# The up projection of sequences three to eight in seven products of quarters

**Profiler page.** One profiled execution on the slowest core, in us unless ns is written; L12 is line 12 of the kernel. 1 busy time (PEld: TensorE's weight loads), 2 busy tenths in 40 slices (PEclk: granted clock), 3 DMA queues, 4 the chain that ended last, 5 costly groups with the idle time before them and its releaser, 6 DMA issues.

```text
span 825.4 us, 11505 instructions
## 1 busy us (share of the span) xinstructions
PE 818.3 (99%) x3630; PEld 674.4 (82%) x3630; DVE 572.8 (69%) x1067; ACT 320.5 (39%) x601; POOL 145.3 (18%) x162
## 2 busy tenths in 40 slices
PE   8999999999999999999999999999999999999998
PEld 6788888888888888888888888888888888888886
DVE  7965776689685685957859578695686856776423
ACT  5575333543443333433424335143341432424332
POOL 2468003002030020400203002130021201121000
PEclk9999999999999999999999999999999999999999
DMA  8377517463136632265223662346512555114511
GB/s 283 103 268 264 208 56 289 122 220 105 52 116 193 176 104 96 98 190 174 78 102 116 189 168 61 102 140 191 168 48 89 185 170 165 51 64 130 145 32 52
DMA packets 62716, 114.78 MB, mean 139 GB/s; under 512 B 7904, under 2 KB 8032, under 8 KB 62688
## 3 DMA queue, kind: packets, MB, share of 16 engines
q1 hardware_dynamic: 62688, 114.43, 43.8%
HBM read 97.60 MB, written 16.81 MB: 139 GB/s over the span
## 4 chain that ended last, share of the span: by engine, by line
PE 97%; DVE 2%; DMA 0%; SPq 0%; ACT 0%; issue 0%
PE bank L1350 14%; PE bank L1351 14%; PE bank L1364 14%; PE bank L1365 14%; PE bank L1233 8%; PE bank L1232 8%; PE bank L1231 8%; PE bank L1288 5%; PE bank L1290 5%; PE bank L1289 5%; PE bank L1372 1%; DVE win_lo L899 1%; PE bank L1245 0%; DMA res<-in_w_in 0%; PE bank L1238 0%; DVE zt_lo L892 0%
## 5 line engine op out<-in xcount | busy, mean ns | idle before, releaser
L1350 PE MATMUL bank<-zt_hi,up_ring 128*128 128x512 f32 x480 | 187.7, 391 | 0.0
L1351 PE MATMUL bank<-zt_lo,up_ring 128*128 128x512 f32 x480 | 186.9, 389 | 0.0
L1042 DVE TENSOR_TENSOR hid_lo<-full,hid_hi 128x512 fp32r<-128x512 f32 x128 | 94.4, 742 | 124.8 <-ACT hid_hi L713 124.5
L712 ACT ACTIVATE full<-bank,uscale_c 128x512 f32<-128x512 f32 x128 | 88.1, 688 | 230.5 <-PE bank L1351 230.1
L1364 PE MATMUL bank<-down_ring,hid_hi 128*128 128x512 f32 x416 | 161.9, 389 | 0.0
L1365 PE MATMUL bank<-down_ring,hid_lo 128*128 128x512 f32 x416 | 161.9, 389 | 0.0
L1351 PEld LDWEIGHTS bank<-zt_lo,up_ring 128*128 128x128 f32 x480 | 90.1, 188 | 18.5
L1350 PEld LDWEIGHTS bank<-zt_hi,up_ring 128*128 128x128 f32 x480 | 90.1, 188 | 18.5
L699 ACT ACTIVATE junk<-kvb 128x512 bf16<-128x512 f32 x64 | 40.4, 631 | 164.0 <-DVE kvb L922 134.7
L1364 PEld LDWEIGHTS bank<-down_ring,hid_hi 128*128 128x128 f32 x416 | 78.1, 188 | 17.0 <-DVE hid_lo L1042 0.8
L1365 PEld LDWEIGHTS bank<-down_ring,hid_lo 128*128 128x128 f32 x416 | 78.1, 188 | 16.0
(11 more groups left out here) (190 smaller groups left out, 1441.5 us busy)
## 6 DMA issues: line engine op xcount, KB each, us to landing
up_ring<-up_store SPq DMA_DIRECT2D x108, 256.0 KB, 2.6
down_ring<-down_store SPq DMA_DIRECT2D x96, 256.0 KB, 2.6
res<-in_x SPq DMA_DIRECT2D x8, 1024.0 KB, 5.4
out<-res SPq DMA_DIRECT2D x32, 256.0 KB, 2.0
xz<-in_x_cols SPq DMA_DIRECT2D x6, 1024.0 KB, 5.5
xz<-in_up SPq DMA_DIRECT2D x16, 256.0 KB, 3.9
xz<-in_down SPq DMA_DIRECT2D x14, 256.0 KB, 4.4
kvb<-in_x SPq DMA_DIRECT2D x14, 256.0 KB, 3.5
```

Source lines behind the costliest of these rows:

```text
L712: nc.scalar.activation(full[:, c % FULL_SLOTS, :], bank[:], ACT.Relu, scale=uscale_c[:, c:c + 1])
L1042: nc.vector.tensor_tensor(hid_lo[:, c % HID_SLOTS, :], full[:, c % FULL_SLOTS, :], hid_hi[:, c % HID_SLOTS, :].bitcast(F32), ALU.subtract) ...
L1350: mm(bank[:], sign[:, k, :], zt_hi[:, k, :], start=(k == 0), stop=False)
L1351: last = mm(bank[:], sign[:, k, :], zt_lo[:, k, :], start=False, stop=(k == K - 1))
```

**Starting point.**

| what | value |
|---|---|
| median of three runs | 825.64 us |
| time of the profiled execution | 827.16 us |
| its span | 825.4 us |
| TensorE matmul busy | 818.3 us, 99% of the span |
| VectorE busy | 572.8 us, 69% |
| ScalarE busy | 320.5 us, 39% |
| GpSimd busy | 145.3 us, 18% |
| chain that ended last | 97% TensorE, 2% VectorE |
| DMA queue of the kernel | 114.43 MB, 43.8% of 16 engines' span |

**Task.**

```python
xn = _layernorm(x)                                   # x: (8, 512, 512)
# attention block, on layernorm(xn) * gamma + beta
Q, K, V = split(Xn @ W_in + b_in); K, V = rotary(K), rotary(V)
A = 0.5 * sum(cos_sim(K) * cos_sim(V), axis=-2) + 0.5
attn = (A[:, None, :] * Q) @ W_out + b_out + xn
# feed-forward block
hidden = relu(einsum('bsd,hd->bsh', xn, sign(up_weight)) * up_scale)      # 2048 hidden features
ffn = einsum('bsh,dh->bsd', hidden, sign(down_weight)) * down_scale * output_scale
out = x + attn + ffn
```

**Modification.** From the third sequence on, two neighbouring chunks (256 hidden features) form a pair that is computed as a 2 by 2 block product in Winograd's form with seven products. Each product has 2 x 2 matmuls of 256 columns: 28 of 256 columns for a pair, where before there were 16 of 512. Three banks take the products as running sums X, Y and Z. ScalarE copies X (scaled) into `snap` three times as it grows and once more into `full`; VectorE joins the copies with Y and Z into the rest of `full`. ReLU into `hid_hi` and the difference `hid_lo` follow from `full`. The signs and four sums of them are stored by pair (`up_store`, the sums made by GpSimd in the second sequence) and come back as four groups, each into a single slot. The products of the first pair lie between those of keys and values; later ones between halves of `down_proj`. One of the four query products is moved ahead of the last two chunks of the down projection. Rows for the next sequence's statistics are loaded into `xz` (two at a time), and the square roots of the statistics come behind the copies of a pair. The first two sequences keep the plain form.

```diff
+PRODUCT_GROUP = {1: (0, 0), 2: (0, 2), 5: (1, 0), 6: (1, 2), 4: (2, 0), 3: (2, 2), 7: (3, 0)}
+LAST_OF_GROUP = (2, 6, 3, 7)
+PAIRS = 8
+UP_ORDER = ([(1, 0), (2, 0), (5, 0), (6, 0), (7, 0), (4, 0), (3, 0), (1, 1), (2, 1), (5, 1)]
+            + [(p, j + (p in (1, 2, 5))) for j in range(1, PAIRS) for p in (6, 7, 4, 3, 1, 2, 5)
+               if j + (p in (1, 2, 5)) < PAIRS])
+UP_AT = {product: n + 1 for n, product in enumerate(UP_ORDER)}
+BANK_OF = (7, 4, 5, 6)
...
+        snap = sb("snap", [P, 3, SEQ // 2])
+        ident = snap[:, 0, 0:P]
...
+        X, Y, Z = (banks[i][:, 0:SEQ // 2] for i in (4, 5, 6))
...
+            def up_group(j, g):
+                n = D if g < 3 else 2 * P
+                sp.dma_start(up_ring[:, g].rearrange("p k h -> p (k h)")[:, 0:n].bitcast(F32), up_store[j, g][:, 0:n]
+                             ).then_inc(up_in[g], 16)
+            def next_group(b, j, g):
+                sp.wait_ge(up_mm, up_done(b, LAST_OF_GROUP[g], j))
+                up_group((j + 1) % PAIRS, g)
...
+            def snapshot(b, j, i):
+                p, c = ((1, 2 * j), (6, 2 * j + 1), (7, 2 * j + 1))[i - 1]
+                act.wait_ge(up_mm, up_done(b, p, j))
+                nc.scalar.activation(snap[:, i - 1, :], X, ACT.Copy,
+                                     scale=uscale_c[:, c:c + 1]).then_inc(snapped, 1)
+            def even_high(b, j):
+                act.wait_ge(up_mm, up_done(b, 4, j))
+                if j:
+                    act.wait_ge(hid_set, b * H + (2 * j - 1))
+                    act.wait_ge(kv_biased, kv_done(b, D5B))
+                nc.scalar.activation(high_rows(full[:, 0, :]), X, ACT.Copy,
+                                     scale=uscale_c[:, 2 * j:2 * j + 1]).then_inc(copied, 1)
+            def hidden_hi(b, c):
+                j = c // 2
+                if c % 2 == 0:
+                    act.wait_ge(copied, b * PAIRS + (j + 1 - 2 * PAIRS))
+                    act.wait_ge(joined, joined_11(b, j))
+                else:
+                    act.wait_ge(joined, joined_12(b, j))
+                if c >= HID_SLOTS:
+                    act.wait_ge(down_mm, b * H + (c - HID_SLOTS + 1))
+                nc.scalar.activation(hid_hi[:, c % HID_SLOTS, :], full[:, c % 2, :], ACT.Relu).then_inc(relu_set, 1)
...
+            def sequence(b, last):
+                norms(b, 0, False)
+                snapshot(b, 0, 1)
+                norms(b, 1, False)
+                snapshot(b, 0, 2)
+                snapshot(b, 0, 3)
+                even_high(b, 0)
+                hidden_hi(b, 0)
+                snapshot(b, 1, 1)
+                hidden_hi(b, 1)
+                for j in range(1, PAIRS):
+                    snapshot(b, j, 2)
+                    if j < 3:
+                        norms(b, j + 1, False)
+                    snapshot(b, j, 3)
+                    even_high(b, j)
+                    hidden_hi(b, 2 * j)
+                    hidden_hi(b, 2 * j + 1)
+                    if j + 1 < PAIRS:
+                        snapshot(b, j + 1, 1)
+                    if j == 4 and not last:
+                        roots(b + 3, slice(0, R))
...
-                accumulate(base, b, 1)
-                products(base, b, 2, 0)
+                join_11(b, 0)
+                join_22(b, 0)
                 plus(b, P4B, D6B, kvb[:, 1, 0, :], 3, bk)
...
+            def join(b, j, c, rows, region, i):
+                nc.vector.scalar_tensor_tensor(out=rows(full[:, c % 2, :]), in0=region,
+                                               scalar=uscale_c[:, c:c + 1], in1=snap[:, i - 1, :], op0=ALU.mult,
+                                               op1=ALU.add).then_inc(joined, 1)
+            def join_11(b, j):
+                dve.wait_ge(snapped, snap_done(b, j, 1))
+                dve.wait_ge(up_mm, up_done(b, 2, j))
+                if j:
+                    dve.wait_ge(hid_set, b * H + (2 * j - 1))
+                else:
+                    dve.wait_ge(kv_biased, kv_done(b, D5B))
+                join(b, j, 2 * j, low_rows, Z, 1)
+            def join_22(b, j):
+                dve.wait_ge(snapped, snap_done(b, j, 3))
+                if j:
+                    dve.wait_ge(hid_set, b * H + 2 * j)
+                else:
+                    dve.wait_ge(kv_biased, kv_done(b, D6B))
+                join(b, j, 2 * j + 1, high_rows, Y, 3)
+            def join_12(b, j):
+                dve.wait_ge(up_mm, up_done(b, 3, j))
+                join(b, j, 2 * j + 1, low_rows, Y, 2)
+            def summed_lo(b, c):
+                dve.wait_ge(relu_set, b * H + (c + 1))
+                nc.vector.scalar_tensor_tensor(out=hid_lo[:, c % HID_SLOTS, :], in0=full[:, c % 2, :], scalar=0.0,
+                                               in1=hid_hi[:, c % HID_SLOTS, :].bitcast(F32), op0=ALU.max,
+                                               op1=ALU.subtract).then_inc(hid_set, 1)
...
+            def behind_join(base, b, j, last):
+                if j == 1:
+                    products(base, b, 2, 0)
+                if j == 2:
+                    products(base, b, 3, 1)
+                    residual(base, b, 0)
+                if j == 3:
+                    combine(base, b)
+                if j == 4 and not last:
+                    step(row_stats(3, xz[:, 3, :]))
+                    landed(base, count[0])
+                    moments(base, slice(0, R))
+                if j == 5:
+                    attention_scale(b)
+                    attention_bias(base)
+                    residual(base, b, 1)
+                if j >= 6 and not last:
+                    normalise_cols(base, b, 2 * (j - 6), False)
+            def behind_split(base, b, j, last):
+                if j < 3:
+                    accumulate(base, b, j + 1)
+                if j == 3 and not last:
+                    dve.wait_ge(x_rows_in, b * (16 * R) + 16 * R)
+                    for r in range(3):
+                        step(row_stats(r, xz[:, r, :]))
+                if j == 4 and not last:
+                    next_scales(base, b)
+                if j == 4:
+                    residual(base, b, 3)
+                if j == 5:
+                    residual(base, b, 2)
+                if j >= 6 and not last:
+                    normalise_cols(base, b, 2 * (j - 6) + 1, False)
+            def sequence(b, last, base):
+                count[0] = 0
+                step(nc.vector.tensor_copy(cur[:], nxt[:, 1:4, :]))
+                keys_values_7(base, b)
+                for j in range(PAIRS):
+                    if j:
+                        join_22(b, j)
+                        behind_join(base, b, j, last)
+                    join_12(b, j)
+                    summed_lo(b, 2 * j)
+                    summed_lo(b, 2 * j + 1)
+                    if j + 1 < PAIRS:
+                        join_11(b, j + 1)
+                    behind_split(base, b, j, last)
+                if not last:
+                    dve.wait_ge(z_set, b * K + 2 * K)
+                outputs_7(base, b, last)
...
                 product(z, quarter(0, 1, 1), K_LOW, True)
+                pe.wait_ge(out_set, b * R)
+                up_product(b, 1, 0)
                 pe.wait_ge(kv_biased, kv_done(b, D6A))
                 product(x0, quarter(1, 1, 0), T4, False)
+                up_product(b, 2, 0)
                 pe.wait_ge(kv_biased, kv_done(b, D1B))
                 product(x1, summed_quarter(S2, 1), T2, False)
+                up_product(b, 5, 0)
                 pe.wait_ge(kv_biased, kv_done(b, D5A))
                 product(w, summed_quarter(S1, 1), T1, True)
+                up_product(b, 6, 0)
                 pe.wait_ge(kv_biased, kv_done(b, D4B))
                 product(x1, summed_quarter(S3, 1), T3, False)
+                up_product(b, 7, 0)
                 pe.wait_ge(kv_biased, kv_done(b, D3B))
                 product(w, summed_quarter(S4, 1), V_LOW, False)
-
-            def last_keys(b):
+                up_product(b, 4, 0)
                 pe.wait_ge(kv_biased, kv_done(b, D6B))
-                product(3, quarter(1, 1, 1), T4, False)
-
-            def up_proj(b, c, first, plain):
+                product(x1, quarter(1, 1, 1), T4, False)
+                up_product(b, 3, 0)
+                up_product(b, 1, 1)
+                up_product(b, 2, 1)
+                up_product(b, 5, 1)
+            def up_product(b, p, j):
+                group, at = PRODUCT_GROUP[p]
+                if p in (1, 5, 7, 4):
+                    pe.wait_ge(up_in[group], b * 128 + (16 * j - 192))
+                if p == 1 and j:
+                    pe.wait_ge(copied, b * PAIRS + (j - 2 * PAIRS))
+                if p == 5 and j:
+                    pe.wait_ge(joined, joined_12(b, j - 1))
+                if p == 6:
+                    pe.wait_ge(snapped, snap_done(b, j, 1))
+                if p == 7:
+                    pe.wait_ge(snapped, snap_done(b, j, 2))
+                if p == 4:
```

(170 more changed lines are left out.)

360 lines of the change are left out of this document (193 added, 167 removed).

**Outcome.** New time over old: 1.0245, so slower.

The changed kernel takes 846.31 us (median of four runs, 845.22 to 846.70) against 825.59 us of the kernel before beside it: a ratio of 1.0245, interval 1.0227 to 1.0262. It is slower, and lies above the range. (The diff above leaves out the line `else:` ahead of the second wait of `even_high`.)

What follows compares the result with a forecast made beforehand. TensorE was taken to set the pace, busy for all of 100 us in a late sequence. From 825.6 us, less 12.8 us for shorter matmuls, plus 4 us of waits, it predicted about 817 us, range 804 to 831.

Steps and rivals of the forecast that it cites:

- a gain of 12.8 us in the six later sequences: TensorE's matmuls per pair of chunks: 3.63 us to 3.36 us, 0.27 us saved, 12.8 us over 48 pairs.
- 4 us of waits: TensorE waiting in shorter, longer chains, with joins late in some pairs: 0.5 to 1 us a sequence, 4 us in all.
- the added signs as traffic alone: Extra sign traffic was said to fit beside a DMA share of 0.43; no time was charged for it.
- VectorE's busy time, an estimated 81 of 98 us: VectorE in a late sequence: three joins of some 0.4 us per pair add 10 us to its 71 us.
- joins late behind residual and statistics: VectorE's joins were to come late in some pairs, with that work in between; allowed 0.5 to 1 us a sequence.
- The rate of the shorter matmuls: TensorE's 256-column matmuls: 120 ns each, from 227 ns for 512 columns with about 13 ns that do not scale.
- The strongest way to be slower: 256-column matmuls start every 130 ns, leaving no gain, and waits come to 1.5 us a sequence: 835 us; any slower result 0.21.

**Why the prediction was wrong.**

**The main cause.** The prediction was 817 us, from a gain of 12.8 us in the six later sequences and 4 us of waits; the time was 846.31 us, slower than the 825.59 us of before. The step that failed is the count of places where the change costs time: the sum held only the sequences that use the seven products, and looked at the added signs as traffic alone. What it put at nothing, the making of the sums, cost 15.0 us. The second sequence, in which GpSimd prepares the sums of signs for them, became 15.0 us longer (84.9 us in place of 69.9 from the first product out of the ring to the third sequence). With the sums alone left out, and all loads and stores kept, this stretch was 69.9 us again and the kernel took 829.55 us, 16.8 us less. That settles the cause: TensorE there waits for what SyncE's queue and VectorE bring late, and they are late through GpSimd's sums. About 3 of the 15.0 us came on top of the waits, as the granted clock fell to the level of 1.2 GHz for some microseconds after two of them.

**Why the sums hold so much.** GpSimd takes 2.9 to 4.2 us for the four subtractions of a pair, which alone would fit into the 7.26 us that TensorE needs for a pair. But they stand in a loop: load of the odd chunk, sums, store, next load, 8 to 10 us around in the trace. SyncE waits for the sums in the order of its queue, so the pieces of `w_in` that have nothing to do with them were issued 12 us late, and VectorE, in its own order, then gave the next hidden part late. TensorE stood 4.8 us for signs of odd chunks and 4.4 us for the hidden part. No single mend gave it back: with the odd load moved ahead of the wait the stretch was still 81.0 us, with the stores in GpSimd's own queue 86.4 us, with the load moved and two staging places for the sums (beside moved work of the later pairs) 77.7 us. What holds the last 7.8 us of these was not tried by itself. The Trainium skill, "DMA: Bandwidth & Descriptors", section "Issuing engines are not separate DMA queues", says that starting transfers from several engines saves only the time of issuing them. With the stores started by GpSimd the kernel took 848.04 us, so nothing was gained; as GpSimd then also waited for the landing of its own stores, this run does not show that the rule is the reason.

**The waits in the later sequences were sized too small.** The prediction allowed 0.5 to 1 us a sequence, 4 us in all, since it compared VectorE's busy time, an estimated 81 of 98 us, with the length of the sequence. The five repeated ones had 2.7 to 3.5 us each of late matmul starts and the last one 1.3 us, about 17 us in all. In a repeated one that is more than the gain of 2.2 us (8 pairs x 0.272), so it became 1.1 us longer. The mechanism had been named, joins late behind residual and statistics; what was missed is that they stand in one chain with ScalarE's work: a join 1 us late holds the ReLU, the ReLU holds the copy, and TensorE waits twice, for the join and for the copy. With the residual and the normalising moved to other places of VectorE's order, and nothing else, TensorE's idle time ahead of the products that take sums of rows fell from 6.8 us to 0.3 us over all sequences, a repeated sequence fell by 1.6 us to 99.36 us, and the kernel to 837.86 us.

**The residual is slowed by GpSimd, by the trace.** Its addition for the first row block took 1.66 to 1.67 us in place of 0.69 us in all six later sequences; in the fourth it ended 0.56 us after a multiplication of GpSimd that had begun before it. The additions for the other row blocks of these sequences, with no GpSimd instruction beside them, took 0.69 us. The Trainium skill, "SBUF — State Buffer", section "SBUF: two separate sides", says that VectorE with two operands in SBUF and GpSimd lock a pair of ports against each other for a whole instruction; these times agree. The added 0.98 us is about as much as TensorE's late starts behind that residual (1.0 us), so the overlap may be what made the join late there. No run isolated it: the moved residual took 1.66 us again, under another GpSimd instruction, but at a place where no late start of TensorE followed.

**What was right.** The rate of the shorter matmuls: 120 ns from start to start, as estimated from 227 ns for 512 columns (half would be 113 ns). The Trainium skill, "TensorE: Matmul & The Clock Gate", section "Back-to-back issue gap", gives 262 cycles for 256 columns taken alone, 109 ns at 2.4 GHz; with weights loaded for each matmul the trace has 120 ns, and the measurement decides. So the gain was really made: by these rates it is 0.272 us a pair (16 x 227 ns less 28 x 120 ns), 13 us over 48 pairs, where the prediction has 12.8. Of it 0.5 us shows in the last sequence, which has no next one to prepare. Also right was that the added traffic itself is harmless: 138.55 MB in place of 114.43 MB, and with the sums left out TensorE had no wait in the 69.9 us of the second sequence. Wrong was only to stop there, for a store costs the wait in front of it too.

The strongest way to be slower, as the prediction put it (130 ns per matmul and 1.5 us of waits, 835 us), had the wrong reason: the matmuls were not slower, and the largest loss lay in a sequence that it did not look at.

**What to carry to other kernels.**

Cost the preparation of a change like its use: list each new wait in an in-order queue, and what stands behind it, even if its engine is busy for a small share of the time. A loop of load, sums, store and load has to be summed by its latencies around (here 8 to 10 us) and held against the time of the engine that it feeds (7.26 us). Where a new form cuts the columns of the bounding engine by an eighth but makes it depend on other engines within a microsecond, the order of the others' work decides whether the gain stays.

**What the hardware showed beside that.**

- From the second pass through the repeated body on, VectorE stands idle for 2.25 to 2.54 us before its first instruction there, with nothing in the trace that it waits for; in the kernel before it is 0.0 us. VectorE has 1211 instructions in place of 1067, and the queue that brings instructions 37 packets in place of 13. In the first products of the sequence TensorE then starts up to 0.47 us late behind VectorE. Whether VectorE waits there for its instructions was not tried. VectorE's timeline:

```profile
542.96 0.17 DVE L1453 COPY cur<-nxt 128x12 f32<-128x12 f32 x1 [2.25 <-issue]
```

- A product that has to wait loses about 0.1 us more than its wait: the matmul behind it starts 0.19 to 0.22 us later in place of 0.12 (the rows at 376.46 and 376.65). In the undisturbed stream a weight load starts 0.12 us ahead of its matmul; the one of the matmul of 376.46 starts at 376.43, 0.03 us ahead of it, and the next load at 376.53.
